# Moving the hi/lo splits of context and x tiles off GpSimd, normalising first, and swapping a key unit with an output unit

**Profiler page.** One profiled execution on the slowest core, in us unless ns is written; L12 is line 12 of the kernel. 1 busy time (PEld: TensorE's weight loads), 2 busy tenths in 40 slices (PEclk: granted clock), 3 DMA queues, 4 the chain that ended last, 5 costly groups with the idle time before them and its releaser, 6 DMA issues. The chain is left out here.

```text
span 2131.6 us, 63759 instructions
## 1 busy us (share of the span) xinstructions
PE 1930.1 (91%) x23772; PEld 1437.8 (67%) x23772; DVE 1417.1 (66%) x2924; ACT 1390.5 (65%) x2447; POOL 1567.7 (74%) x1473
## 2 busy tenths in 40 slices
PE   2799989998999899989999899989998999957998
PEld 1677767776777677766777677767776777635887
DVE  4466666665666566665667566657665666637996
ACT  1577767775777577766777677757776777624665
POOL 2577887787777877787778777787778777526886
PEclk7899999999999999999999999999999999987999
DMA  4443333333333433332333333333333333001110
GB/s 136 97 103 77 84 76 97 77 98 70 101 72 86 99 94 78 91 98 54 92 76 96 81 98 78 83 82 98 79 91 93 78 96 73 16 21 40 43 47 30
DMA packets 170084, 169.46 MB, mean 79 GB/s; under 512 B 88055, under 2 KB 110839, under 8 KB 169501
## 3 DMA queue, kind: packets, MB, share of 16 engines
q1 hardware_dynamic: 169708, 165.01, 30.5%
q0 software_dynamic: 48, 0.13, 0.1%
HBM read 63.33 MB, written 17.83 MB: 38 GB/s over the span
## 5 line engine op out<-in xcount | busy, mean ns | idle before, releaser
L620 POOL TENSOR_SCALAR probs<-probs,rinv 128x1024 f32<-128x1024 f32 x512 | 589.7, 1154 | 368.6 <-DVE rinv L915 361.3
L908 DVE CUSTOM_DVE_ANT_0 s_ps<-s_ps,mask_bias 128x1024 f32<-128x1024 f32 x512 | 630.9, 1232 | 280.1 <-PE s_ps L704 270.4
L847 ACT ACTIVATE probs<-s_ps,low 128x1024 f32<-128x1024 f32 x512 | 568.4, 1110 | 1.6 <-DVE low L908 1.6
L719 PE MATMUL m_ps<-pt,v_sb 128*64 128x512 f32 x2048 | 472.2, 603 | 1.1 <-DVE pt L876 0.9
L687 PEld LDWEIGHTS t_ps<-ident,probs 64*128 64x128 f32 x8192 | 318.3, 140 | 163.4 <-issue 163.4
L876 DVE COPY pt<-t_ps 128x512 f32<-128x512 f32 x512 | 350.5, 685 | 107.1 <-PE t_ps L687 93.1
L687 PE MATMUL t_ps<-ident,probs 64*128 64x64 f32 x8192 | 353.7, 226 | 49.8 <-POOL probs L620 31.6
L818 ACT ACTIVATE pt<-t_ps 128x512 f32<-128x512 f32 x512 | 306.1, 598 | 119.9 <-PE m_ps L719 98.7
L719 PEld LDWEIGHTS m_ps<-pt,v_sb 128*64 128x64 f32 x2048 | 136.9, 138 | 265.5 <-issue 264.0
L703 PE MATMUL s_ps<-k_hi,q_hi 64*128 64x512 f32 x512 | 243.5, 476 | 1.7 <-ACT probs L847 1.7
L704 PE MATMUL s_ps<-k_hi,q_hi 64*128 64x512 f32 x512 | 243.6, 476 | 0.0
(11 more groups left out here) (151 smaller groups left out, 4807.5 us busy)
## 6 DMA issues: line engine op xcount, KB each, us to landing
q_hi<-q_hi SPq DMA_DIRECT2D x128, 128.0 KB, 2.3
q_lo<-q_lo SPq DMA_DIRECT2D x128, 128.0 KB, 2.3
raw_w<-in_wq SPq DMA_DIRECT2D x32, 256.0 KB, 4.1
raw_w<-in_wk SPq DMA_DIRECT2D x32, 256.0 KB, 2.8
wq_hi<-wq_hi SPq DMA_DIRECT2D x64, 128.0 KB, 2.3
wq_lo<-wq_lo SPq DMA_DIRECT2D x64, 128.0 KB, 2.3
raw_in<-in_ctxT SPq DMA_DIRECT2D x32, 256.0 KB, 3.9
raw_w<-in_wv SPq DMA_DIRECT2D x32, 256.0 KB, 3.8
```

The lines of the kernel that those rows point to most:

```text
L620: pool.tensor_scalar(tile, tile, rinv[:, t:t + 1], 1.0, ALU.mult, ALU.mult).then_inc(normed, 1)
L719: last = pe.matmul(out, now[:, g, 2 * j + r], chunk, start=j == 0, stop=j == QT - 1)
L847: act.activation(probs[:, t % (2 * QT)], s_ps[:, t % 2], ACT.Exp, bias=low[:, t:t + 1], scale=-1.0, accum_out=rowsum[:, t:t + 1]).then_inc ...
L908: dve.tensor_tensor_reduce(out=tile, in0=tile, in1=bias, scale=1.0, scalar=LARGEST, op0=ALU.add, op1=ALU.min, accum_out=low[:, s:s + 1]).t ...
```

**Starting point.**

| what | value |
|---|---|
| median of 3 runs | 2138.21 us (2135.7 to 2142.01) |
| profiled execution: its own time / its span | 2133.48 / 2131.6 us |
| TensorE (PE) busy | 1930.1 us, 91% |
| GpSimd (POOL) busy | 1567.7 us, 74% |
| VectorE (DVE) / ScalarE (ACT) busy | 1417.1 / 1390.5 us, 66% / 65% |
| L620 POOL, normalise one 128x1024 tile | 1154 ns, 512 times |
| L625 POOL, low part of one k unit | 1282 ns, 128 times |
| L601 POOL, low part of wk (median) | 1272 ns, 31 times |
| L430 SyncE, copies within wk_hi and wk_lo: issue to landing (median) | 2.0 us |
| TensorE busy, 375 to 600 us | 212.29 of 225 us, granted clock 0.98 |

**Computes.**

```python
# x (8, 512, 256), context (8, 1024, 256), all float32
q = layernorm(x) @ Wq.T                 # (8, 512, 1024)
k, v = split(context @ Wkv.T, 2)        # (8, 1024, 1024) each
sim = einsum('bhid,bhjd->bhij', q, k) * 64 ** -0.5
attn = softmax(where(mask, sim, -max))
x = x + einsum('bhij,bhjd->bhid', attn, v) @ Wout.T + b_out
h = layer_norm(gelu(layer_norm(layernorm(x)) @ ternary(w1).T + b1))
out = x + h @ ternary(w2).T + b2
```

**Modification.**

1. In each slot, GpSimd first normalises and makes the k or q low part, and does the slot's split jobs after these; before it did the jobs first.
2. The splits of the x and context tiles leave GpSimd: ScalarE makes `hi`, VectorE makes `lo`, two tiles in each of slots 2, 6 and 10 of a batch's last step. Loads of the last two context tiles are issued earlier in SyncE's order.
3. The key unit ("k", 1, 0) goes from slot 11 to slot 9 and the output unit ("o", -1, 0) from slot 9 to slot 11. The job that splits wk stays in slot 5.

```diff
 UNITS = {0: ("v", 0, 1), 1: ("q", 0, 1), 3: ("k", 0, 2), 4: ("k", 0, 3), 5: ("v", 0, 2), 7: ("v", 0, 3),
-         8: ("q", 1, 0), 9: ("o", -1, 0), 11: ("k", 1, 0), 12: ("o", -1, 1), 13: ("k", 1, 1), 15: ("v", 1, 0)}
+         8: ("q", 1, 0), 9: ("k", 1, 0), 11: ("o", -1, 0), 12: ("o", -1, 1), 13: ("k", 1, 1), 15: ("v", 1, 0)}
...
-JOBS = {0: [("us", -1, 0)], 2: [("wq", 1, 0)], 3: [("xn", 1, 0)], 4: [("xn", 1, 1)], 5: [("wk", 1, 0)],
-        8: [("us", -1, 1)], 9: [("ctx", 1, 0)], 10: [("ctx", 1, 1), ("wv", 1, 0)], 11: [("ctx", 1, 2)],
-        12: [("ctx", 1, 3)], 15: [("wo", 0, 0)]}
+JOBS = {0: [("us", -1, 0)], 2: [("wq", 1, 0)], 5: [("wk", 1, 0)], 8: [("us", -1, 1)], 10: [("wv", 1, 0)],
+        15: [("wo", 0, 0)]}
+TILE_SPLITS = {2: [("xn", 0), ("xn", 1)], 6: [("ctx", 0), ("ctx", 1)], 10: [("ctx", 2), ("ctx", 3)]}
...
 # sync
                 store_tile_of_y(at)
+                for kind, m in TILES_IN[2 * RAW:]:
+                    load_tile_in(at, kind, m)
                 store_tile_of_xn(at)
                 double_queries(at, 1, 0)
-                for kind, m in TILES_IN[2 * RAW:]:
-                    load_tile_in(at, kind, m)
...
 # gpsimd, body: the same loop over jobs, moved from the head of the slot to
 # behind the normalisation and the low part of the k or q unit
                 for s in range(SLOTS):
-                    jobs = [j for j in JOBS.get(s, []) if has_job(at, j[0], j[1])]
-                    for kind, dn, m in jobs:
...
                     dn, g, j = at_lag(s, 1)
                     if valid(at, dn):
...
                         pool.tensor_scalar(tile, tile, rinv[:, t:t + 1], 1.0, ALU.mult, ALU.mult).then_inc(normed, 1)
...
+                    jobs = [j for j in JOBS.get(s, []) if has_job(at, j[0], j[1])]
+                    for kind, dn, m in jobs:
...
 # scalar
+            def round_tile(at, kind, m):
+                wait_batch(act, piece_in[kind, m], at, 16, 32)
+                if kind == "xn":
+                    wait_step(act, unit["q"], at, 2, 2)
+                else:
+                    wait_step(act, unit["k"], at, 4, 4 if m >= DC else 3)
+                    wait_step(act, unit["v"], at, 4, m + 1)
+                src, hi, lo = tile_operands(kind, m)
+                act.activation(hi, src, ACT.Copy).then_inc(tile_hi[kind], 1)
...
+                    for kind, m in TILE_SPLITS.get(s, []) if takes_tiles(at) else ():
+                        round_tile(at, kind, m)
                     if burst and valid(at, dt):
                         take_chunk(at, dt, gt, jt)
...
 # vector
+                    for kind, m in TILE_SPLITS.get(s, []) if takes_tiles(at) else ():
+                        src, hi, lo = tile_operands(kind, m)
+                        wait_batch(dve, tile_hi[kind], at, TILES_OF[kind], TILES_OF[kind] + m + 1)
+                        dve.tensor_tensor(lo, src, hi.bitcast(F32), ALU.subtract).then_inc(tile_split[kind], 1)
                     if burst and valid(at, dt):
                         take_chunk(at, dt, gt, jt)
```

More of the change, by code:

```diff
@@ L65 @@
 X_AHEAD = QT + 1
-JOBS = {0: [("us", -1, 0)], 2: [("wq", 1, 0)], 3: [("xn", 1, 0)], 4: [("xn", 1, 1)], 5: [("wk", 1, 0)],
-        8: [("us", -1, 1)], 9: [("ctx", 1, 0)], 10: [("ctx", 1, 1), ("wv", 1, 0)], 11: [("ctx", 1, 2)],
-        12: [("ctx", 1, 3)], 15: [("wo", 0, 0)]}
-PIECES = {"wo": 1, "wk": 1, "ctx": 4, "wq": 1, "xn": 2, "wv": 1, "us": 2}
+JOBS = {0: [("us", -1, 0)], 2: [("wq", 1, 0)], 5: [("wk", 1, 0)], 8: [("us", -1, 1)], 10: [("wv", 1, 0)],
+        15: [("wo", 0, 0)]}
+TILE_SPLITS = {2: [("xn", 0), ("xn", 1)], 6: [("ctx", 0), ("ctx", 1)], 10: [("ctx", 2), ("ctx", 3)]}
+PIECES = {"wo": 1, "wk": 1, "wq": 1, "wv": 1, "us": 2}
+TILES_OF = {"xn": 2, "ctx": 4}
 WEIGHTS = ("wq", "wk", "wv", "wo")
@@ L113, in has_job, with takes_tiles @@
 def has_job(at, kind, dn):
-    return valid(at, dn) and (kind not in ("xn", "ctx") or turn(at, dn) == 0)
+    return valid(at, dn)
+def takes_tiles(at):
+    return at[1] == QUADS - 1 and valid(at, 1)
 def is_first(at):
@@ L351, in attention_stage @@
         split = {k: sem(f"split_{k}") for k in PIECES}
+        tile_hi = {k: sem(f"tile_hi_{k}") for k in TILES_OF}
+        tile_split = {k: sem(f"tile_split_{k}") for k in TILES_OF}
         doubled = {w: sem(f"doubled_{w}") for w in ("wq", "wk", "wv")}
@@ L433, in load_tile_in @@
             def load_tile_in(at, kind, m):
-                if not has_job(at, kind, 1):
+                if not takes_tiles(at):
                     return
@@ L438, in load_tile_in @@
                 before, m0 = TILES_IN[user]
-                count = 2 * (m0 + 1)
-                wait_batch(sp, split[before], at, 2 * PIECES[before],
-                           count + (2 * PIECES[before] if p >= RAW else 0))
+                wait_batch(sp, tile_split[before], at, TILES_OF[before],
+                           m0 + 1 + (TILES_OF[before] if p >= RAW else 0))
                 dst = raw_in[:, p % RAW]
@@ L540, in operands, with tile_operands, wait_tiles @@
                 return u_raw[:, m], u_hi[:, m], u_lo[:, m]
[L541 to L545, removed]
             hi, lo = {"wq": (wq_hi, wq_lo), "wk": (wk_hi, wk_lo), "wv": (wv_hi, wv_lo), "wo": (wo_hi, wo_lo)}[kind]
             return raw_w[:, WEIGHTS.index(kind) % 2].rearrange("p (c n) -> p c n", c=DC), hi[:, 0:DC], lo[:, 0:DC]
+        def tile_operands(kind, m):
+            src = raw_in[:, TILES_IN.index((kind, m)) % RAW]
+            if kind == "ctx":
+                return src.rearrange("p (c n) -> p c n", c=CHUNKS), ctx_hi[:, m], ctx_lo[:, m]
+            return src.rearrange("p (c n) -> p c n", c=DC), xn_hi[:, DC * m:DC * (m + 1)], xn_lo[:, DC * m:DC * (m + 1)]
         def wait_split(eng, at, kind, dn, count):
[L551 to L554, removed]
+            wait_step(eng, split[kind], at, 2 * PIECES[kind], count + 2 * PIECES[kind] * dn)
+        def wait_tiles(eng, at, kind, dn, count):
+            wait_batch(eng, tile_split[kind], at, TILES_OF[kind], count + TILES_OF[kind] * ((at[1] + dn) // QUADS))
         @block.gpsimd
@@ L574, in before_split @@
                     return
[L575 to L578, removed]
+                wait_step(pool, loaded[kind], at, 16, 16 * (dn + 1))
                 if kind == "wo":
                     wait_step(pool, unit["o"], at, 2, 2 * dn)
-                if kind == "wk" or (kind == "ctx" and m == 0):
+                if kind == "wk":
                     wait_step(pool, unit["k"], at, 4, 4 * dn)
-                if kind == "wq" or (kind == "xn" and m == 0):
+                if kind == "wq":
                     wait_step(pool, unit["q"], at, 2, 2 * dn)
-                if kind == "wv" or (kind == "ctx" and m == 0):
+                if kind == "wv":
                     wait_step(pool, unit["v"], at, 4, 4 * dn)
@@ L627, in body @@
                             .then_inc(done[kind], 1)
+                    jobs = [j for j in JOBS.get(s, []) if has_job(at, j[0], j[1])]
+                    for kind, dn, m in jobs:
+                        before_split(at, kind, dn, m)
+                        src, hi, lo = operands((kind, dn, m))
+                        if is_first(at):
+                            wait_split(pool, at, kind, dn, 2 * m)
+                        stand_alone(pool, passed_pool)
+                        pool.tensor_scalar(hi, src, 1.0, 1.0, ALU.mult, ALU.mult).then_inc(split[kind], 1)
+                        if not is_first(at):
+                            wait_split(pool, at, kind, dn, 2 * m + 1)
+                            pool.tensor_tensor(lo, src, hi.bitcast(F32), ALU.subtract).then_inc(split[kind], 1)
                     if s == X_VAR and valid(at, 1):
@@ L728, in ready @@
                     if m < 2:
-                        wait_split(pe, at, "ctx", dn, 4 * (m + 1))
+                        wait_tiles(pe, at, "ctx", dn, 2 * (m + 1))
                 elif kind == "q" and m == 0:
@@ L732, in ready @@
                     wait_step(pe, doubled["wq"], at, 64, 64 * dn + 64)
-                    wait_split(pe, at, "xn", dn, 4)
+                    wait_tiles(pe, at, "xn", dn, 2)
                 elif kind == "v" and m == 0:
@@ L736, in ready @@
                     wait_step(pe, doubled["wv"], at, 64, 64 * dn + 64)
-                    wait_split(pe, at, "ctx", dn, 2)
+                    wait_tiles(pe, at, "ctx", dn, 1)
                 elif kind == "o" and m == 0:
@@ L799, in evacuate @@
                 place = RING.index(UNITS[(s - 1) % SLOTS])
[L800 to L803, removed]
+                for back in range(2, len(RING), 2):
+                    kind0, ahead, m0 = RING[place - back]
+                    ahead += (s - 1) // SLOTS - (1 if place < back else 0)
+                    if valid(at, ahead):
+                        wait_step(act, done[kind0], at, PER_QUAD[kind0], PER_QUAD[kind0] * ahead + m0 + 1)
+                        break
                 if kind == "o":
```

**Effect.** Run time went up by 7.1%.

The changed kernel took 2289.19 us (median of 4 runs, 2286.42 to 2290.8), the kernel before 2137.48 us (4 runs). The ratio is 1.0705, 95% interval 1.0685 to 1.0725: slower by 7%.

The account below looks back on a forecast made before the run. The prediction took TensorE to bound the attention stage, so that time moves with its waits alone. 2138 - 99 - 17 + 170 + 60 gave about 2255 us, range 2180 to 2315 us.

Parts of the forecast that it names:

- The wait for the copies of wk: Key unit in slot 9: TensorE waits 5 to 7 us, say 5.5, for wk's copies in 31 steps, 170 us.
- The part of the unit's position: Slot 9 instead of slot 11: the copies of wk land 3.8 to 4.7 us late in every step.
- The part of GpSimd's order: On GpSimd, one normalisation and one k low part ahead of the wk split add 1 to 2.4 us.
- The clock: TensorE after waits for wk's copies: the lowered clock costs 2 us a step, 60 us.
- waits at the batch boundaries: Seven ctx_lo waits of about 4 us go; the clock regained after them saves about 2.5 us each, 17 us in all.
- What the change removes: TensorE's waits for u_lo (1.1 us a step), the normalised tile (0.9) and ctx_lo (4 us seven times): 99 us at most.
- The term left out of the sum: ScalarE's and VectorE's added work in three slots per batch may delay chunk copies about 1 us each, 20 us at most.
- The other side: Wk's copies arrive in time because GpSimd reaches the split earlier; only removals count, about 2045 us; chance of faster 0.10.

**Why the prediction was right.**

The forecast was 2255 us with a range of 2180 to 2315, against 2138 before; 2289 was measured. The main cause is that the key unit, moved from slot 11 to slot 9 (8.9 us earlier in a step), now needs its weights, copied to the other half of the partitions, before SyncE can have issued the copies: TensorE waited 178.2 us for them in 32 waits, where the kernel before had waited 8.4 us, once.

**The wait for the copies of wk: right in place and size, with two errors that offset each other.** The argument was that sixteen copies are issued one after another behind the split of wk and land 2.0 us later; that slot 9 comes 3.8 to 4.7 us before that; and that GpSimd's new order adds up to 2.4 us. It gave 5 to 7 us in each of 31 steps, say 5.5, 170 us in all. Measured were 5.6 us a wait, 169.8 us more than before. That this wait is the cause was shown by halving the number of copies with nothing else changed: the wait fell to 22.2 us and the kernel to 2073.9 us, 3% below the kernel before.

**The part of the unit's position: counted too long.** With GpSimd's order alone put back (its split jobs again ahead of the normalisation) the wait was 3.3 us a step, less than the 3.8 to 4.7 forecast. The forecast added the 2.0 us of landing to the end of the last issue, but they run from its start: the last copy landed 1.94 us after its issue began and 1.33 us after it ended (median of the steps of the kernel before). The 0.9 us that the forecast took off TensorE's own time, for a wait on the normalised tile that would go, changed nothing in this stretch: from the start of slot 2's multiplication of probabilities by values to its readiness for slot 9's unit TensorE took 23.75 or 23.76 us (medians) in all six kernels, with that wait and without it.

**The part of GpSimd's order: at the top of what was allowed.** One normalisation and one k low part ahead of the wk split were put at 1 to 2.4 us. The wait of 5.6 us, less the 3.3 with the old order, makes 2.3 us. The trace agrees: counted from the same start in slot 2, the split of wk ended after 14.46 us with the old order and after 16.81 us with the new one. With the old order the kernel took 2234.4 us. The position of the key unit is the larger part. That the two parts add to the 5.5 us forecast is in part luck.

**The clock: right in kind, 11 us short.** The forecast took 60 us for the waits of the key units and gave 17 us back for waits at the batch boundaries that go, 43 us net; TensorE's busy time rose by 54.0 us, from 1930.1 to 1984.1. Its matmuls behind a wait for the copies run at a granted clock of 0.50. The kernel with half as many copies is busy for 1915.9 us: 68.2 us less than the changed kernel, 2.1 us for each of its 32 waits (60 were counted), and 14.2 us less than the kernel before (17 were counted). The Trainium skill, page "TensorE: Matmul & The Clock Gate", section "HAM oscillation — how this bites in real kernels", describes a kernel whose clock falls in a long wait for a DMA before every tile, so that the return to full clock is paid for every tile and not once. The trace agrees: all 31 waits for the copies after the kernel's first key unit were followed by a first pair of matmuls of 0.58 us, where behind the waits of up to 1.55 us in the kernel with half as many copies it takes 0.39 us.

**What the change removes: 10 us less than counted.** The waits for u_lo, the normalised tile and ctx_lo were taken as gone whole, 99 us. They went from 98.9 to 9.4 us, so 89.5 us came back; four stay, one of 4.5 us for u_lo and three for the normalised tile.

**The term left out of the sum.** The forecast named up to 20 us for ScalarE's and VectorE's new work and left it out. It should have been in. In the changed kernel TensorE waited 14.0 us for VectorE's chunk copies (5.5 before), 19.1 us in transposes that show no releaser (12.6), 4.2 us for the output addition (0.9), and 4.6 us for the x tile's copy (0.5): 22 us more. Not all of it is the tile split's. With the tiles moved alone the chunk copies cost 18.0 us, the transposes without a releaser 14.1 us and the x tile's copy 4.2 us: 18 us more than before, so this is the price of the tile split there. The wait for the output addition comes with the output unit's new slot (4.1 to 4.4 us with it in slot 11, 0.9 us with it in slot 9), and about 5 us of the transposes' with normalising first. The split still pays: the kernel with the tiles moved alone took 2107.1 us, 1.3% less than before.

The terms of the forecast add to 2252 us, given as about 2255: 114 us above before. To it come 11 us of clock, 10 us of waits that did not go and 22 us that were left out: 157, and the two profiled spans are 157.4 us apart.

**The other side.** The rival was that the copies would be in time after all, for about 2045 us. The removals alone would give 2138 - 99 - 17 = 2022; it takes the 20 us left out to come near 2045. With half as many copies the kernel comes close to that case: 2073.9 us, with 22.2 us of the wait left.

**Why swap the units at all.** With the units put back and GpSimd still normalising first, the kernel took 2206.5 us: the output unit waited 3.7 us a step for u_lo, which GpSimd now makes behind a normalisation that itself waits for VectorE. So normalising first needs the output unit later, and that puts a key unit in slot 9, which needs the copies earlier. With sixteen copies each of the two moves loses alone as well: beside the tiles moved alone (2107.1 us), the swap cost 127 us and normalising first 99 us.

**What to carry to other kernels.**

Before a consumer is moved forward, follow its operands back through every hand-over to the first engine, and compare the whole chain with the new start: here a split, sixteen issues of 0.7 us and a landing 1.3 us after the last of them. The kernel before showed no wait on this chain after its first step, and no row of its waits tells how early it was: 5.7 us in the step looked at, less than the 8.9 us by which the unit moved. Slack like this has to be read from the timeline. A run of small copies on one queue is priced by their number: half as many of twice the size took half as long to issue, and took 9.4% off the changed kernel's time. The Trainium skill, page "Trainium Kernel Development and Optimization", section "Key Constraints", says that issuing DMAs from several engines saves only the sequencer's issue time; no run here issued the copies from a second engine, but issue time is just what was short, so whether that would help as much as fewer copies is open.

**What the runs showed of the hardware.**

In these kernels the time of an issue hardly depends on the bytes or on the number of 256-byte pieces: sixteen copies of 32 KB took 11.3 us to issue and eight of 64 KB 5.8 us (medians of 32 steps; 0.70 and 0.72 us each), with a median of 2.0 and 2.2 us from the start of an issue to landing.

A wait can bring the clock down, and its length alone does not decide it. All 25 waits for the copies in the kernel with half as many, of up to 1.55 us, were followed by a first pair of matmuls of 0.38 or 0.39 us, and the clock stayed at 1.00 for the next 4 us. All 31 waits of 4.1 to 6.9 us in the changed kernel were followed by 0.58 us. With GpSimd's order alone put back, six waits for the copies of 1.6 to 2.45 us left the clock at 1.00, and all 26 of 2.9 us and more were followed by half clock, at once or within 4 us. The 30 waits of 3.7 us in the kernel with the units put back were followed by 0.58 us in 17 cases and by 0.38 or 0.39 us in 13; in all of these 13 the clock fell later, though TensorE was already at work (from 1 to 4 us after the wait it was granted 0.51 to 0.59 on average). The windows of one of them:

```profile
913.60:917.20 3.60, 0.00 (x0) 0.00 (x0) 1.31 (x3) 1.48 (x3) 3.32 (x5) 1.00 0.27 47
917.20:919.00 1.80, 1.71 (x28) 1.74 (x30) 0.00 (x0) 0.00 (x0) 1.80 (x2) 0.94 0.42 109
919.00:921.00 2.00, 2.00 (x23) 1.52 (x20) 0.69 (x1) 1.70 (x3) 0.49 (x1) 0.50 0.34 66
```

There are exceptions on both sides. Near the end of attention in the kernel before, a single wait of 1.73 us for u_lo was followed by 0.56, behind a stretch at 1.00:

```profile
1845.00:1852.00 7.00, 6.75 (x94) 4.57 (x90) 4.63 (x8) 4.55 (x10) 3.02 (x3) 1.00 0.01 2
1853.00:1854.80 1.80, 0.07 (x4) 0.06 (x2) 1.44 (x4) 0.77 (x2) 1.72 (x3) 1.00 0.00 0
1856.00:1858.00 2.00, 2.00 (x28) 1.95 (x27) 0.69 (x1) 1.41 (x2) 0.82 (x1) 0.56 0.00 0
```

And in the kernel with the units put back a pause of 2.95 us before a transpose, at 1005.6 us, left the clock at 1.00. So a wait for the copies of 2.9 us or more cost clock each time here, shorter ones did not, and neither length is a bound that holds for other waits.
